# The last five narrowings of an expert layer moved into the attention behind it, their weights read in place

### Which function is being tuned?

```python
xn = layernorm(x)
# attention: 16 heads of 8
latent = (xn @ Wk + xn @ Wv) @ W_down_kv
q, k, v = xn @ Wq, latent @ W_up_k, latent @ W_up_v
scores = clip(q @ k.T * scale) * decay            # decay = exp(-1e-4 * |i - j|)
attn = (softmax(clip(scores)) @ v) @ Wo
# experts: 8, top 2 of them per token, hidden width 512
top_w, top_i = softmax(top_k(xn @ Wr.T + br, 2))
for e in range(8):
    moe += weight(e) * (gelu(xn @ W1[e].T + b1[e]) @ W2[e].T + b2[e])
out = x + attn + layernorm(moe + xn) * ln_w + ln_b
```

### What does the change do?

- Five narrowings (tiles 34 to 38, before: 37 and 38) are done in the attention, behind the scores of units 0, 1, 2, 7 and 11, all five in bank 6. In the loop the steps 33, 35, 37 and 39 narrow nothing; the hidden tiles 27 to 38 are kept in the part of `stacked` that the second batch's rows fill later.
- `narrow` and `add_bias` read the second weights and bias in `panels` itself, at an address from a register that holds the tile's owner; the panel copy shrinks from 1156 to 516 columns and may be replaced as soon as the gelu is done. TensorE loads the owner of each narrowing in the loop just ahead of it, and those of the last five in the steps that narrow nothing and behind the last widening.
- Only the unused rows of `stacked` are cleared by DMA (6 copies of 128 KB instead of 4 of 768 KB), two at the first step, four in the attention. The stores of the last rows, the rows of the second batch and the second load of x follow them.
- The value products of batches 2 and 3 move from units 5, 7, 11, 13 to 25, 27, 30, 32 and from bank 6 to bank 7. GpSimd does the parts of batch 2 and half of batch 3 ahead of its gathers, and starts the parts of batch 1 after the last panel copy.

```diff
+WIDE = F + FC
...
+STORED_FROM = 27
+SKIPPED = (33, 35, 37, 39)
+LATE_TILES = 5
+LATE_FROM = WORK - LATE_TILES
...
-        panel = shared[:, 8 * UNIT - 4 * PANEL:8 * UNIT].rearrange("p (a w) -> p a w", a=4)
+        panel = shared[:, 8 * UNIT - 4 * WIDE:8 * UNIT].rearrange("p (a w) -> p a w", a=4)
...
+        stored = stacked[:, 1].rearrange("p a j s -> p a (j s)").bitcast(fp32).rearrange("p a (n c s) -> p a n c s", n=4, c=FC)
...
+        NARROW_AT = {0: LATE_FROM, 1: LATE_FROM + 1, 2: LATE_FROM + 2, 7: LATE_FROM + 3, 11: LATE_FROM + 4}
+
+
+        VALUE_PARTS = {25: (2, 0), 27: (2, 1), 30: (3, 0), 32: (3, 1)}
+        KEEP_VALUES = {26: (2, 0), 28: (2, 1), 31: (3, 0), 33: (3, 1)}
...
                 if splits:
+                    pool.wait_ge(panel_ready, WORK)
                     split(1)
+                    split(2)
+                    for step in range(SPLIT_STEPS // 2):
+                        split_step(3, step)
                 for u in range(2):
                     pool.wait_ge(y_out[u], 16 * (Y_PAIRS // 2))
                 pool.wait_ge(y_read, WORK)
                 pool.wait_ge(rows_ready, 1)
-                for b in range(2):
+                for n in range(each):
+                    gather(0, n)
+                    if splits and n < SPLIT_STEPS // 2:
+                        split_step(3, SPLIT_STEPS // 2 + n)
+                pool.wait_ge(weights_ready, 1)
+                for b in (1, 2):
                     for n in range(each):
                         gather(b, n)
-                        if splits:
-                            split_step(2 + b, n)
-                    if splits:
-                        for n in range(each, SPLIT_STEPS):
-                            split_step(2 + b, n)
-                pool.wait_ge(weights_ready, 1)
-                for n in range(each):
-                    gather(2, n)
-                    combine_step_of(n // 4, n % 4)
+                        if n % 2:
+                            combine_step_of(b - 1, n // 2)
                 pool.wait_ge(xb_step, 1)
                 for n in range(each):
                     gather(3, n)
-                    if n < 4:
-                        root_step_of(0, n)
-                    else:
-                        combine_step_of(2, n - 4)
+                    if n % 2:
+                        combine_step_of(2, n // 2)
+                for n in range(4):
+                    root_step_of(0, n)
...
+            STACK_AT = {7: (0, RIGHT), 9: (0, LEFT), 11: (0, KEYS), 12: (1, LEFT)}
+
+            def zero_rows(kind):
+                for row in range(len(PRODUCTS), ROW_STEP):
+                    sp.dma_start(stacked[row::ROW_STEP, 1, kind, :, :], stacked[row::ROW_STEP, 0, kind, :, :]).then_inc(zeros_in, 16)
+
+            def store_pair(pair):
                 count = min(2, WORK - 2 * pair)
                 sp.wait_ge(y_read, 2 * pair + count)
                 sp.dma_start(y_tiles[:, 2 * pair:2 * pair + count, :], y_rows[:, pair % 2, 0:count, :]).then_inc(y_out[pair % 2], 16)
-                if pair < ZERO_PARTS:
-                    part = slice(pair * words // ZERO_PARTS, (pair + 1) * words // ZERO_PARTS)
-                    sp.dma_start(stacked_words[:, 1, part], stacked_words[:, 0, part]).then_inc(zeros_in, 16)
-                if pair == ZERO_PARTS:
-                    sp.wait_ge(zeros_in, ZERO_PARTS * 16)
+
+            sp.wait_ge(rows_clear, 3)
+            for pair in range(LATE_FROM // 2):
+                store_pair(pair)
+                if pair == 0:
+                    zero_rows(LEFT)
                 for half in range(2):
                     if pair - half in STACK_AT:
                         b, kind = STACK_AT[pair - half]
                         for product in in_order(kind)[3 * half:3 * half + 3]:
                             stack_row(b, kind, product)
 
-            sp.wait_ge(panel_ready, WORK)
-            sp.dma_start(x_again, x_tiles).then_inc(x_back, 16)
             sp.wait_ge(flag_ready, 1)
...
             with sp.If(fast == 1):
-                for b in range(1, B):
-                    if b == 1:
-                        stack_rows(b, RIGHT)
-                        stack_rows(b, KEYS)
-                    else:
-
-                        unit_of = (b - 1) * UNITS // B
-                        for kind in (RIGHT, KEYS, LEFT):
-                            for product in in_order(kind):
-                                sp.wait_ge(fast_scores, unit_of)
-                                stack_row(b, kind, product)
-                                unit_of += 1
+                for pair in range(LATE_FROM // 2, Y_PAIRS - 3):
+                    store_pair(pair)
+                sp.wait_ge(y_psum, STORED_FROM + 8)
+                zero_rows(RIGHT)
+                stack_rows(1, RIGHT)
+                for pair in range(Y_PAIRS - 3, Y_PAIRS):
+                    store_pair(pair)
+                zero_rows(KEYS)
+                stack_rows(1, KEYS)
+                sp.dma_start(x_again, x_tiles).then_inc(x_back, 16)
...
+            experts_of = {}
+
+            def load_owner(i):
+                experts_of[i] = pe.value_load(owner[0:1, i:i + 1], min_val=0, max_val=EXPERTS - 1)
+
             def narrow(i):
+                e = experts_of[i]
                 pe.wait_ge(hidden_ready, i + 1)
                 if i < 2:
                     pe.wait_ge(qk_ready[B - 1], i + 1)
+                elif i < LATE_FROM:
+                    pe.wait_ge(y_read, i - 1)
                 else:
-                    pe.wait_ge(y_read, i - 1)
+                    pe.wait_ge(y_read, i)
                 for c in range(FC):
-                    last = nc.tensor.matmul(ps[:, Y_BANKS[i % 2], 0:D], hidden_of(i)[:, c, :], panel[:, i % 4, F + c * D:F + (c + 1) * D],
+                    last = nc.tensor.matmul(ps[:, y_bank(i), 0:D], hidden_of(i)[:, c, :],
+                                            panels[:, bass.ds(e, 1), WIDE + c * D:WIDE + (c + 1) * D],
                                             start=(c == 0), stop=(c == FC - 1))
                 last.then_inc(y_psum, 1)
 
+            pe.wait_ge(owners_ready, 1)
+            narrowed = 0
             for n in range(WORK + 1):
 
                 if 1 <= n <= 2:
@@ -791,16 +831,20 @@
                     project(B - 1, (n,))
                 if n > 2:
                     widen(n - 1)
-                if 2 <= n < WORK - 1:
-                    narrow(n - 2)
+                if n in SKIPPED:
+                    load_owner(LATE_FROM + SKIPPED.index(n))
+                elif n >= 2:
+                    load_owner(narrowed)
+                    narrow(narrowed)
+                    narrowed += 1
+                if n == WORK:
+                    load_owner(WORK - 1)
                 if n in NORMS_AT:
...
+                    if n == UNITS // B:
+                        pe.wait_ge(zeros_in, 6 * 16)
...
+                        pe.wait_ge(y_read, LATE_FROM)
+                    elif round == 1:
                         pe.wait_ge(y_read, WORK)
-                    elif round == 1:
-                        pe.wait_ge(v_ready[B - 1], 2)
                     else:
                         pe.wait_ge(fast_heads, 2 * (round - 1))
+                        if round == 2:
+                            pe.wait_ge(v_ready[B - 1], 2)
...
-                scores(0)
-                narrow(WORK - 2)
-                scores(1)
-                narrow(WORK - 1)
                 for n in range(UNITS + OUTPUTS_AFTER):
-                    if 2 <= n < UNITS:
+                    if n < UNITS:
                         scores(n)
                     duo, odd = divmod(n - OUTPUTS_AFTER, 2)
                     if 0 <= duo < DUOS and not odd:
                         outputs(duo)
+                    if n in NARROW_AT:
+                        narrow(NARROW_AT[n])
                     if n in VALUE_PARTS:
+                        if VALUE_PARTS[n] == (2, 0):
+                            pe.wait_ge(fast_heads, 2)
                         value_part(*VALUE_PARTS[n])
                     if n in PROJECT_PARTS:
...
+                if 2 <= i < STORED_FROM:
                     act.wait_ge(y_psum, i - 1)
+                elif i >= STORED_FROM + 8:
+                    act.wait_ge(y_psum, i - 7)
                 for c in range(FC):
                     last = nc.scalar.activation(hidden_of(i)[:, c, :], ps[:, i % 2, c * P:(c + 1) * P], ACT.Gelu,
-                                                bias=panel[:, i % 4, 2 * F + D + c:2 * F + D + c + 1])
+                                                bias=panel[:, i % 4, F + c:F + c + 1])
...
-                    if n == 1:
-                        act.wait_ge(y_psum, WORK)
-                    if n == 3:
-                        act.wait_ge(y_read, WORK)
...
+            experts_of = {i: v.value_load(owner[0:1, i:i + 1], min_val=0, max_val=EXPERTS - 1) for i in range(2)}
+
+            def load_owner(i):
```

(107 more changed lines are left out.)

### What did one profiled run look like?

How to read it: one execution, slowest core, us unless ns; L and a number is a source line. 1 busy time by engine, 2 the same in 40 slices (tenths; PEclk the granted TensorE clock), 3 DMA queues, 4 the chain that set the end, 5 groups by cost and what they waited for, 6 DMA issues and landing times.

```text
span 239.3 us, 4978 instructions
## 1 busy us (share of the span) xinstructions
PE 218.7 (91%) x1656; PEld 118.8 (50%) x1656; DVE 175.7 (73%) x408; ACT 195.5 (82%) x372; POOL 187.6 (78%) x201
## 2 busy tenths in 40 slices
PE   8989699999999999998999899999998999999971
PEld 3945579998999999984321111111111132131211
DVE  1778757868888687785667868677788786878653
ACT  2496789866666666678999899999999999999950
POOL 7660488898888766895999999999899999999700
PEclk9979999999999999999999999999999999999997
DMA  6998015681337746614960136611466001001011
GB/s 189 458 409 370 32 42 198 226 300 50 86 96 216 180 120 150 172 48 130 266 146 22 32 102 182 170 51 29 118 191 161 27 0 48 0 0 48 1 44 51
DMA packets 18765, 30.88 MB, mean 129 GB/s; under 512 B 3104, under 2 KB 15296, under 8 KB 18480
## 3 DMA queue, kind: packets, MB, share of 16 engines
q1 hardware_dynamic: 16128, 25.61, 32.8%
q0 software_dynamic: 2272, 4.66, 8.3%
q10 hardware_dynamic: 336, 0.25, 0.4%
HBM read 13.27 MB, written 4.65 MB: 75 GB/s over the span
## 4 chain that ended last, share of the span: by engine, by line
PE 50%; ACT 23%; issue 9%; DVE 9%; DMA 5%; POOL 2%; SPq 0%; POOLq 0%; DVEq 0%
ACT shared L1062 23%; PE ps L780 13%; PE ps L769 13%; PE ps L863 8%; PE ps L837 5%; DMA shared<-xn_scr,source_i 3%; DVE ps L1324 2%; PE ps L758 2%; DMA x_sb<-x_tiles 2%; DVE qT_sb L1341 2%; PE ps L874 2%; PE ps L680 1%; PE ps L700 1%; POOL x_sb L354 1%; PE ps L635 1%
## 5 line engine op out<-in xcount | busy, mean ns | idle before, releaser
L1062 ACT ACTIVATE shared<-ps 128x1024 f32<-128x1024 f32 x128 | 119.0, 1077 | 3.3 <-DVE ps L1324 2.9
L1324 DVE TENSOR_TENSOR ps<-ps,mend_sb 128x256 f32<-128x256 f32 (+1 forms) x128 | 69.5, 561 | 29.2 <-PE ps L837 27.5
L863 PE MATMUL ps<-shared,v_sb 128*18 128x512 f32 x512 | 67.4, 598 | 0.6 <-ACT shared L1062 0.6
L409 POOL DMA_INDIRECT shared<-xn_scr,source_i x39 | 48.1, 1234 | 23.2 <-DVE source_i L1163 10.2
L1025 ACT ACTIVATE shared<-ps,shared 128x128 f32<-128x128 f32 x156 | 44.5, 368 | 19.2 <-PE ps L769 18.2
L837 PE MATMUL ps<-stacked 64*128 64x512 bf16 x256 | 49.2, 386 | 8.8 <-ACT shared L1062 4.0
L837 PEld LDWEIGHTS ps<-stacked 64*128 64x128 bf16 x256 | 12.2, 93 | 77.3 <-ACT shared L1062 72.0
L1181 DVE COPY shared<-panels 128x1156 f32 x37 | 33.1, 898 | 12.2 <-DVE y_rows L1247 8.4
L769 PE MATMUL ps<-shared 128*128 128x128 f32 x312 | 41.4, 276 | 0.5 <-issue 0.5
L780 PE MATMUL ps<-shared 128*128 128x128 f32 x312 | 41.5, 276 | 0.0
L769 PEld LDWEIGHTS ps<-shared 128*128 128x128 f32 x312 | 38.2, 192 | 1.8 <-issue 1.2
(11 more groups left out here) (182 smaller groups left out, 242.0 us busy)
## 6 DMA issues: line engine op xcount, KB each, us to landing
panels<-weights SPq DMA_DIRECT2D x1, 4624.0 KB, 19.2
stacked<-parts SPq DMA_DIRECT2D x36, 128.0 KB, 3.4
stacked<-early SPq DMA_DIRECT2D x36, 128.0 KB
stacked<-stacked SPq DMA_DIRECT2D x4, 768.0 KB
y_scr<-y_rows SPq DMA_DIRECT2D x19, 128.0 KB
x_sb<-x_tiles SPq DMA_DIRECT2D x4, 256.0 KB, 4.7
xn_scr<-x_sb SPq DMA_DIRECT2D x2, 512.0 KB, 8.5
panels<-x_tiles SPq DMA_DIRECT2D x1, 1024.0 KB
```

Source lines behind the costliest of these rows:

```text
L409: nc.gpsimd.indirect_dma_start(x_rows[:, i % X_SLOTS, :], None, xn_scr, bass.IndirectOffsetOnAxis(ap=source_i[:, i:i + 1], axis=0)).then_i ...
L863: last = nc.tensor.matmul(ps[32 * g:32 * g + 2 * VW, out_bank(round), :], v_flat[:, at:at + 2 * VW], probs_fast[:, duo % DUO_SLOTS, g // 2 ...
L1062: nc.scalar.activation(probs_fast[:, duo % DUO_SLOTS, couple, :, :], ps[:, score_bank(n):score_bank(n) + 2, :], ACT.Exp).then_inc(fast_pro ...
L1324: nc.vector.tensor_tensor(both, both, mend_sb[:, mends].unsqueeze(1).to_broadcast([P, 2, mends.stop - mends.start]), ALU.mult).then_inc(fa ...
```

### How fast was the old version?

| what | value |
|---|---|
| time, median of 3 (lowest to highest) | 241.2 us (240.99 to 241.71) |
| span of the profiled execution (its own time is not listed apart) | 239.3 us |
| busy share of PE, ACT, DVE, POOL | 91%, 82%, 73%, 78% |
| 56 to 104 us (expert loop): PE busy | 48.0 of 48.0 us |
| 140 to 180 us (attention): ACT busy, PE busy | 39.64, 36.62 of 40 us |
| chain that ended last: ACT exponentials, `widen`, `narrow` | 22.6%, 13.3%, 13.3% of the span |
| granted TensorE clock, 56 to 220 us | 1.00 |

### What did the forecast say?

TensorE was taken to bound the expert loop and ScalarE's exponential the attention; -1.4 - 1.0 + 0.9 + 0.4 - 0.4 = -1.5 us gave 239.7 us, between 237.2 and 243.5.

### What happened to the run time?

Change in run time: +0.74%.

The changed kernel took 243.21 us (median of 6, 242.33 to 245.02), the kernel before beside it 241.66 us (median of 6, 240.99 to 241.82): a ratio of 1.0074, with a 95% interval of 1.0045 to 1.0104. It is slower by about 1.55 us, where 1.5 us faster was forecast.

What follows compares the result with a forecast made beforehand.

Steps and rivals of the forecast that it cites:

- Two narrowings fewer ahead of the last widening, 1.4 us: Expert loop: 34 narrowings instead of 36 stand ahead of the last widening; of 2 x 0.9 us about 1.4 us is kept.
- a shorter gather near 50 us, 1.0 us: Expert loop near 50 us: smaller early zero copies shorten the gather that landed after 5.25 us, saving about 1.0 us.
- ScalarE's copy and gelu, 1.42 us: Expert loop: steps without a narrowing come down only to ScalarE's own copy and gelu, 0.28 + 1.14 us.
- The fourth exponential 0.9 us later after the last widening: Attention start: three narrowings sharing one bank wait on mends and bias adds, starting the fourth exponential about 0.9 us later.
- The narrowings at units 7 and 11, 0.2 us each: Attention, units 7 and 11: the two narrowings placed there cost about 0.2 us each.
- The value products in a looser place, 0.4 us better: Attention: value products, 0.64 us each, leave four pairs of units in a row for a looser place, about 0.4 us better.
- Owner loads and addresses in every TensorE step, up to 5 us: Expert loop: if loads and addresses show on TensorE, 34 x 0.15 = 5 us, giving 244.8 us; most was expected to hide.
- the rival that was priced: Expert loop: TensorE's owner loads and addresses cost 5 us, giving 244.8 us; chance of any slower result 0.28.

### Why was the prediction wrong?

The main cause of the slower time is two new waits in the first third of the attention. The first: three narrowings between the first scores share one PSUM bank, so each waits for the bias add of the one before, which VectorE does only behind the next mend. From the exponential of unit 0 to that of unit 3 took 5.93 us instead of 3.17. With two banks alone it took 3.64 us and the kernel 241.53 us instead of 243.21, level with the kernel before. The second: VectorE's copy of the late values waits for both halves of their product, and was placed one unit ahead of the second half; the mends of units 27 and 32 stood behind it on VectorE. From the exponential of unit 26 to that of unit 40 took 15.65 us instead of 12.78. With the copies later alone it took 14.03 us and the kernel 241.76 us, also level. With both repaired the kernel took 241.06 us, and with VectorE's first two owner loads (of the register that says which expert a tile belongs to) moved as well 240.54 us, 0.45% below the kernel before. That is still above the 239.7 us of the forecast. Point by point:

- *Two narrowings fewer ahead of the last widening, 1.4 us, and a shorter gather near 50 us, 1.0 us:* right in kind, and too small in size: from the third to the last widening the profiled runs differ by 3.26 us, not 2.4. Of that 0.79 us lies up to the thirteenth widening, where the slow gather was; that the smaller zero copies shortened it is likely, and not shown, as no run changed them alone. Of the other 2.47 us, 2.7 us come from three steps without a narrowing that take 1.00 us instead of 1.90. The forecast held such a step to ScalarE's copy and gelu, 1.42 us; they ran on into the next step instead. The last step gave 0.5 us back (1.26 to 1.79 us), and small stops of 0.3 us in the kernel before are gone.
- *The fourth exponential 0.9 us later after the last widening:* this is the first step that failed, a term mis-sized. It was 2.2 us (7.37 us from the last widening's start to the fourth exponential before, 9.60 after). The wait was named, but its price was summed from the durations of the instructions, with too little for the pauses between the engines. In the trace the way from one unit's scores over mend, bias add and narrowing to the next unit's scores is 2.4 to 2.8 us, with TensorE idle for 0.93 and 1.29 us in it. TensorE also stood 0.80 us ahead of the first scores, behind register loads and the branch; but with two banks, and that stop unchanged, the way took 7.33 us, so the shared bank alone accounts for the 2.2 us.
- *The narrowings at units 7 and 11, 0.2 us each:* too small, by an estimate. Units 3 to 16 took 13.23 us with them, where thirteen steps at the 0.90 us of the units around them are 11.7 us: about 0.8 us each. The stretch grew by only 0.16 us, because it lost the four value products (13.07 us before).
- *The value products in a looser place, 0.4 us better:* wrong in sign, the second step that failed, and the larger one. Only TensorE's time was costed, and the VectorE copies were not laid beside the products' new units. Units 26 to 40 took 15.65 us instead of 12.78; with the copies later 14.03 us. Those last 1.25 us are hardly less than the 1.4 us (an estimate, 13.07 less 11.7) that the products cost in their old place: little was to be had.
- *Owner loads and addresses in every TensorE step, up to 5 us:* the rival that was priced didn't happen. From widening to widening is 1.90 us in both kernels. A load is about 0.3 us in the records of TensorE's queue, and hides behind products already queued.
- *Not in the sum:* the head. The third widening was 1.43 us later in the profiled run: the first turn of the loop came 0.48 us later, with its gather, and behind it two projections and a widening took 1.25 us more at the lower clock (0.69 granted between 28 and 32 us); 0.3 us was made up again. Moving VectorE's two loads took off 0.54 us by the medians, a difference within the runs' spread.
- *Not in the sum, on the other side:* about 1.5 us were gained around units 25 and 73, where a VectorE division of 0.41 us had taken up to 2.10 us beside GpSimd in the kernel before. Without that luck of phase the change would have lost more.

So the gain that was forecast in the loop came and was larger; it was given back at the start of the attention (2.76 us), where one of three engines in a tight ring was made to wait for the next, and at units 26 to 40 (2.87 us).

### What carries over to other kernels?

Where work is moved into a stage that hands single tiles round several engines, write out for each moved instruction which engine frees its buffer and what stands ahead of that on this engine: three narrowings of about 1.1 us each cost 2.8 us here, 2.3 us of it for want of a second bank. A consumer's place in the order has to move together with its producer's, and its wait count has to be read (here both halves, not one). And price a freed loop by what the next stage does with the earlier start: the first exponential came 2.36 us earlier, the fourth 0.40 us later than before.

### What did the runs show of the hardware?

Short VectorE instructions on SBUF operands alone were stretched until about the end of GpSimd's instruction beside them. With both stalls repaired a 16-column `tensor_scalar` took 1.59 us (0.33 us with the later copies alone) and ended 0.04 us behind GpSimd's subtraction. A 128x256 product of 0.41 us took 2.10 us in the kernel before and ended 0.28 us behind GpSimd's:

```profile
131.93 2.10 DVE L1341 TENSOR_TENSOR qT_sb<-out_heads,inv_fast 128x256 f32<-128x256 f32 x1
...
132.46 1.29 POOL L376 TENSOR_TENSOR folded<-qT_sb,fold_sb 128x512 f32<-128x512 f32 x1
```

The Trainium skill, page "SBUF — State Buffer", section "Who interferes with whom", says that VectorE and GpSimd share one pair of ports under an exclusive lock: a VectorE instruction contends for it in a two-port mode, or with two SBUF inputs beside a GpSimd instruction that reads SBUF. The two ends above agree with that. The page also says that whoever issues first keeps the pair; here VectorE's records start 0.38 and 0.53 us ahead of GpSimd's, so the rows don't show which was first.

Here a register load cost TensorE nothing in the loop that it bounds (1.90 us a step with and without), and showed where the engine had nothing queued: 0.80 us at the hand-over, behind the last of three loads and the branch, and 1.58 us for two on VectorE. In the run with two banks and the later copies, but the loads still in front, these two are on the chain that ended last (start, us, what; DVEq is VectorE's queue):

```profile
27.07 0.56 DVEq L1222
...
27.97 0.32 DVEq L1222
...
29.02 0.61 DVE v_sb L1240
...
29.77 0.45 PE ps L787
30.21 1.73 PE ps L709 x2
```

Behind it the two projections took 1.73 us at the lower clock, where the same two took 0.87 us before. In four of four profiles with the two loads in front the clock fell between 29 and 32 us, in neither of the two with the loads moved, nor in the one of the kernel before. But a stop of 3.11 us without a fall, in one of the two with the loads moved, says that the length of the stop alone does not decide it.
